# A recurrence's additions on GpSimd, and first-layer products on VectorE

## The chip, the cores and the metric

One core of a Trainium2 chip runs the whole program in one launch. The metric is the device time in microseconds (us). The engines are TensorE (PE, matmuls; PEld is its weight load), VectorE (DVE), ScalarE (ACT), GpSimd (POOL) and SyncE (SP, which here only issues DMAs). They run side by side, each in its own order, and wait for one another by semaphores.

## The reference, cut to what matters

Two layers over `x` of shape (4, 512, 128): batch 4, 512 tokens, 128 channels. Each layer is `x + s * silu(ffn(xn))`. In the first layer `s` comes from a recurrence over the tokens, and the feed-forward part begins with a small attention over the batch of 4 (16 heads of 8 channels), followed by a router and 8 experts; in the second layer `s` comes from attention over blocks of the sequence.

```python
xn = _layernorm(x, axis=-1)
px = einsum('btc,dc->btd', xn, W_state) + b_state
def step(state, inp):                 # 512 times, one after the other
    p_t, g_t = inp
    state = tanh(p_t + state)
    return (state, g_t * state)
...
hn = layernorm(xn, ln1_w, ln1_b)      # the first layer's ffn
q, k, v = split(hn @ in_proj_w.T + in_proj_b)
probs = softmax(where(causal, q.k / sqrt(8), -inf))   # over the batch of 4
x1 = xn + (probs @ v) @ out_proj_w.T + out_proj_b
gates = top-2 of softmax(layernorm(x1) @ router_w.T)
y = sum over 8 experts of gate * gelu(h @ w1) @ w2
x = x + s * silu(x1 + y)
```

## The kernel before, in words

The 512 tokens lie in 4 chunks of 128 (on the partitions); a chunk holds the 4 batch entries. The program has three stages.

**First stage.** Normalization, the projections to `px` and to q, k, v, the small attention, its output projection, a second normalization and the router's top two, chunk by chunk. PE projects and transposes. DVE evacuates q, k, v (`heads`), reduces the score products (`att_scores`), normalizes the softmax (`att_probs`) and sums the weighted values (`att_values`). POOL forms the products q*k (`qk_products`) and p*v (`pv_products`), adds a bias (`plus_bias`) and takes the power -0.5 of the variances (`deviation`, `second_norm`).

**Expert stage.** 32 units, one for each of 8 experts and 4 chunks: 2 matmuls of 512 columns, 4 Gelu halves on ACT, 8 matmuls of 128 columns, 4 accumulations on DVE. `prep` then mixes a finished chunk with its slice of the recurrence and normalizes it for the second layer.

**Second layer.** q and k projections (PE, with the evacuation of k on DVE, `k_copy`, to which POOL's sums `positions_of` are added), a policy that chooses experts, and attention over blocks in 8 units of 256 tokens.

**The recurrence** (the chain) runs beside the first two stages. A step is one addition of 128x4 numbers, `px[t] + state[t-1]`, on DVE (line 1325, into PSUM), and one tanh on ACT (line 902, from PSUM). Each waits for the other by `chain_sum` and `chain_state`. The chain also sets the order of the work: DVE takes up other work between two additions, in pieces, from a generator `side()` with a budget `FREE_US` for each step; `until(t)` and `pause` hold that generator back to a step. ACT does its other work after the step that a table names: `XNT_STEP`, `PX_STEP` (copies of the transposed input and of `px`), `ATT_EXP_STEP` (the softmax's exponentials), `ATTT_STEP`, `H2T_STEP` (copies of transposed attention and of the second normalization), `ROUTER_EXP_STEP`, and `MOE_STEP` with `MOE_PERIOD = 9`: unit i's Gelus follow step `MOE_STEP + 9*i`. After step 511, PE turns the last quarter of the states (`turn_state(3)`), and only behind that in its order come the second layer's projections. POOL's order behind the first stage is: halving of `w_out` and of a row, `positions_of(0)`, then for each chunk `deviation(2, c)` and a bias sum.

The chain on DVE, in the kernel before:

```python
nc.vector.tensor_tensor(bank[0][:, 0:B], px[:, t // P, :, t % P], prev, ALU.add).then_inc(chain_sum, 1)
slot[0] = t
budget = min(budget + FREE_US, FREE_US)
while budget > 0.12:
    spent = next(work, None)
```

Of the kernel before, what the change touches and what calls it, by code (L numbers as in the profile page):

```python
# [50 lines left out]
XNT_STEP = (0, 19, 28, 37)  # L51
PX_STEP = (0, 27, 35, 46)
ATT_EXP_STEP = (53, 69, 88, 105)
ATTT_STEP = (98, 120, 143, 168)
H2T_STEP = (134, 151, 174, 194)
ROUTER_EXP_STEP = 204
MOE_STEP = 207
# [3 lines left out]
FREE_US = 0.3  # L61
# [14 lines left out]
def build(nc, ins, out):  # L76
    with ExitStack() as ctx:
# [38 lines left out]
        exps = sb("exps", P, B)  # L116

# [15 lines left out]
        zero_state = sb("zero_state", P, B)  # L133

# [58 lines left out]
        pool = sem("pool_step")  # L193
# [187 lines left out]
        def _(gp):  # L381
            nc.gpsimd.memset(ident[:], 0.0).then_inc(ident_zero, 1)
            nc.gpsimd.memset(exps[:], -0.5).then_inc(consts, 1)
            gp.wait_ge(ident_zero, 1)
# [5 lines left out]
            gp.wait_ge(consts, 3)  # L390

            steps = [0]

            def own(ins_):
                steps[0] += 1
                ins_.then_inc(pool, 1)
                gp.wait_ge(pool, steps[0])
# [5 lines left out]
            def second_norm(c):  # L403

                gp.wait_ge(rstd_ready, c + 1)
                own(nc.gpsimd.tensor_tensor(again[:, c, :], mv[:, 0, c, :, 1], rstd[:, 0, c, :], ALU.mult))
                own(nc.gpsimd.tensor_tensor(again[:, c, :], again[:, c, :], rstd[:, 0, c, :], ALU.mult))
                own(nc.gpsimd.tensor_scalar(again[:, c, :], again[:, c, :], EPS, None, ALU.add))
                nc.gpsimd.tensor_tensor(again[:, c, :], again[:, c, :], exps[:], ALU.pow).then_inc(again_ready, 1)
# [5 lines left out]
            second_norm(0)  # L415
            for c in range(1, CH):
                deviation(0, c)
                if c >= 2:
                    second_norm(c - 1)
            second_norm(CH - 1)  # L420

            def qk_products(c):

                gp.wait_ge(misc_free, MISC_AT[("qkv", c, B - 1)] + 1)
                n = 0
                for s in range(B):
                    q = qkv[:, c, s:s + 1, 0:D].broadcast_to([P, s + 1, D])
                    ins_ = nc.gpsimd.tensor_tensor(prod[:, c, n:n + s + 1, :], q, qkv[:, c, 0:s + 1, D:2 * D], ALU.mult)
                    n += s + 1
                ins_.then_inc(qk_prod, 1)  # L430

            def pv_products(c):
                gp.wait_ge(prob_ready, c + 1)
                n = 0
                for s in range(B):
                    for u in range(s + 1):
                        prb = sc[:, c, s, u, :].unsqueeze(2).broadcast_to([P, H0, HD0])
                        dst = att[:, c, 0, :] if s == 0 else prod[:, c, n, :]
                        ins_ = nc.gpsimd.tensor_tensor(
                            dst.rearrange("p (h d) -> p h d", h=H0), prb,  # L440
                            qkv[:, c, u, 2 * D:3 * D].rearrange("p (h d) -> p h d", h=H0), ALU.mult)
                        n += 1
                ins_.then_inc(pv_prod, 1)

            def plus_bias(c):
                gp.wait_ge(normed, c + 1)
                nc.gpsimd.tensor_tensor(
                    xnb[:, c], xn_tok[:, c], rows0[:, 3 * D:4 * D].unsqueeze(1).broadcast_to([P, B, D]),
                    ALU.add).then_inc(xnb_ready, 1)

            plus_bias(0)
            plus_bias(1)
            plus_bias(2)
            qk_products(0)
            plus_bias(3)
            qk_products(1)
            qk_products(2)
            pv_products(0)
            qk_products(3)
            pv_products(1)  # L460
            pv_products(2)
            deviation(1, 0)
            pv_products(3)
            deviation(1, 1)
            deviation(1, 2)
            deviation(1, 3)
# [51 lines left out]
        def _(pe):  # L518
# [60 lines left out]
            pe.wait_ge(consts, 11)  # L579
# [253 lines left out]
        def _(act):  # L833
# [59 lines left out]
            act.wait_ge(consts, 3)  # L893
# [77 lines left out]
        def _(dve):  # L971
# [8 lines left out]
            def stats_of(ln, c, src, b):  # L980
                own(nc.vector.bn_stats(stats[:, ln, c, b, :], src[:, c, b, :]))
# [16 lines left out]
            def ln_stats(ln, c, src):  # L998

                for b in range(B):  # L1000
                    stats_of(ln, c, src, b)
                    yield 0.2
                base = count[0] - B
                for b in range(B):
                    last = aggr_of(ln, c, b, base + b + 1)
# [5 lines left out]
            def norm(ln, c, src, dst):  # L1011

                dve.wait_ge(rstd_ready, ln * CH + c + 1)
                for b in range(B):
                    ins_ = nc.vector.tensor_scalar(dst[:, c, b, :], src[:, c, b, :], mv[:, ln, c, b, 0:1],  # L1015
                                                   rstd[:, ln, c, b:b + 1], ALU.subtract, ALU.mult)
                    if b == B - 1:
                        ins_.then_inc(normed, 1)
                        if ln == 0 and c:
                            assert slot[0] < XNT_STEP[c], (c, slot)  # L1020
# [4 lines left out]

            dve.wait_ge(d_x[0], 16)
# [4 lines left out]
            dve.wait_ge(d_early, N_EARLY)  # L1031

            def until(t):
                while slot[0] < t:
                    yield None

            def prep(c, meanwhile=None):
# [4 lines left out]
                for i in parts:  # L1042
                    m = own(nc.vector.scalar_tensor_tensor(out=flat(x1[:, c, i]), in0=flat(tz[:, c, i]), scalar=1.0,
                                                           in1=flat(x1[:, c, i]), op0=ALU.add, op1=ALU.mult))
                    yield 0.34
                for h, i in enumerate(parts):
                    dve.wait_ge(vec, m - 1 + h)
                    own(nc.vector.scalar_tensor_tensor(out=flat(mix[:, c, i]), in0=flat(tg[:, c, i]), scalar=1.0,
                                                       in1=flat(x1[:, c, i]), op0=ALU.add, op1=ALU.mult))
                    yield 0.34  # L1050
                dve.wait_ge(sT_ready, c + 1)
                for h, i in enumerate(parts):
                    dve.wait_ge(vec, m + 1 + h)

                    own(nc.vector.scalar_tensor_tensor(out=flat(mix[:, c, i]), in0=turn_bank(c)[:, h * 256:(h + 1) * 256],
                                                       scalar=0.25, in1=flat(mix[:, c, i]), op0=ALU.mult, op1=ALU.mult))
                    yield 0.34
                dve.wait_ge(vec, m + 4)
                dve.sem_inc(sT_free, 1)
                for i in parts:  # L1060
                    own(nc.vector.tensor_tensor(flat(x_tok[:, c, i]), flat(x_tok[:, c, i]), flat(mix[:, c, i]), ALU.add))
                    yield 0.34
                dve.wait_ge(vec, m + 6)
# [28 lines left out]

            def att_scores(c):

                dve.wait_ge(qk_prod, c + 1)
# [442 lines left out]
```

## Time and profile before

| what | value |
|---|---|
| median of 3 runs | 539.54 us (537.52 to 540.66) |
| the profiled execution's own time | 537.7 us |
| its span in the trace | 535.9 us |
| busy: PE, DVE, ACT, POOL | 397.7, 315.6, 223.9, 130.7 us |
| the chain of waits by engine | PE 39%, DVE 36%, ACT 14%, issue 7% |
| the costliest group | tanh of the recurrence, line 902: 512 times, 91.0 us busy, 121.2 us idle before it |

A trace counts from the span's start. Busy time is when an engine executes; idle time before an instruction is put down to the one that released it. A share over the whole span mixes the three stages, so each is read by itself.

### The profile page before, as it was taken

The numbers are of one execution on the slowest core, as the hardware profiler recorded it, in microseconds if no ns is written. First come the engines' busy times: TensorE is split into PE (matmuls) and PEld (weight loads), VectorE is DVE, ScalarE is ACT, GpSimd is POOL, SyncE is SP. The second block draws the span as 40 slices with busy tenths as digits, with TensorE's granted clock in tenths as the row PEclk, the third lists the DMA queues.
The fourth block names the chain that finished last, engine by engine and source line by source line (L and its number), as shares of the span: only waits on it lengthen the run. The fifth ranks groups of instructions, "written<-read, shape, count | busy, mean of one in ns | idle before, by whom it ended". The sixth has DMA issues, their size and how long they took to land.

```text
span 535.9 us, 13294 instructions
## 1 busy us (share of the span) xinstructions
PE 397.7 (74%) x5284; PEld 299.6 (56%) x5284; DVE 315.6 (59%) x1110; ACT 223.9 (42%) x910; POOL 130.7 (24%) x180
## 2 busy tenths in 40 slices
PE   3673025746699998999666097989798989888955
PEld 1331014643575665666464046787778777868754
DVE  2898888887466687877776018344445353535320
ACT  2533334433766666666531054234243424333312
POOL 3582653052000000010010004213151315223141
PEclk9786556656799999999979589899999999999979
DMA  7800000000000000000001810253434343443330
GB/s 243 334 1 0 1 0 1 1 0 0 2 1 1 1 1 1 2 2 1 2 1 32 166 38 1 55 115 80 95 79 93 81 92 80 92 97 74 95 77 11
DMA packets 44049, 27.45 MB, mean 51 GB/s; under 512 B 35411, under 2 KB 40531, under 8 KB 43475
## 3 DMA queue, kind: packets, MB, share of 16 engines
q1 hardware_dynamic: 43986, 26.60, 20.3%
q8 instruction: 41, 0.67, 0.5%
q14 instruction: 22, 0.17, 0.1%
HBM read 17.16 MB, written 9.44 MB: 50 GB/s over the span
## 4 chain that ended last, share of the span: by engine, by line
PE 39%; DVE 36%; ACT 14%; issue 7%; DMA 2%; SPq 1%; POOL 1%; DVEq 0%; ACTq 0%; POOLq 0%
DVE bank L1325 13%; PE bank L683 8%; PE bank L747 6%; ACT state L902 6%; DVE x L1293 6%; PE bank L758 6%; PE bank L692 5%; ACT heads_words L888 4%; PE bank L719 3%; PE bank L729 3%; DVE z_tok L1015 2%; PE bank L793 2%; DVE heads_words L1088 2%; PE bank L528 1%; PE bank L551 1%
## 5 line engine op out<-in xcount | busy, mean ns | idle before, releaser
L902 ACT ACTIVATE state<-bank 128x4 f32<-128x4 f32 x512 | 91.0, 178 | 121.2 <-DVE bank L1325 120.6
L1325 DVE TENSOR_TENSOR bank<-px,state 128x4 f32<-128x4 f32 x511 | 105.6, 207 | 53.6 <-ACT state L902 46.0
L636 PEld LDWEIGHTS bank<-w,heads_words 128*128 128x128 f32 x512 | 61.7, 196 | 36.9 <-ACT heads_words L888 35.1
L636 PE MATMUL bank<-w,heads_words 128*128 128x128 f32 x512 | 66.4, 284 | 14.1 <-ACT heads_words L888 12.7
L683 PE MATMUL bank<-xn2T,w_qkv 128*64 128x128 f32 x1024 | 61.9, 281 | 3.8 <-DVE heads_words L1346 2.6
L626 PE MATMUL bank<-hnT,w 128*128 128x512 f32 x128 | 63.4, 621 | 0.3 <-issue 0.3
L683 PEld LDWEIGHTS bank<-xn2T,w_qkv 128*64 128x64 f32 x1024 | 58.3, 142 | 7.0 <-DVE heads_words L1346 2.9
L1361 DVE TENSOR_REDUCE sums_words<-bank 128x128 f32<-128x512 f32 x32 | 20.2, 683 | 56.7 <-PE bank L719 56.7
L493 POOL TENSOR_TENSOR sums_words<-sums_words,own_token 128x512 f32<-128x512 f32 x32 | 34.0, 1093 | 68.8 <-DVE sums_words L1377 68.8
L401 POOL TENSOR_TENSOR rstd<-var,exps 128x4 f32<-128x4 f32 x12 | 12.2, 1018 | 155.1 <-DVE var L989 155.1
L888 ACT ACTIVATE heads_words<-bank 128x256 f32<-128x256 f32 x128 | 48.6, 380 | 1.0 <-PE bank L626 0.9
L1293 DVE SCALAR_TENSOR_TENSOR x<-bank,gates,x 128x128 f32<-128x128 f32 x128 | 44.2, 345 | 0.0
L915 ACT ACTIVATE heads_words<-bank,bqk 128x128 f32<-128x128 f32 x128 | 35.7, 372 | 18.3 <-PE bank L683 18.3
L935 ACT COPY sums_words<-bank 128x512 f32<-128x512 f32 x32 | 18.0, 587 | 51.5 <-PE bank L729 51.5
L502 POOL TENSOR_TENSOR hnT<-hnT,x 128x128 f32<-128x128 f32 x16 | 10.4, 653 | 113.7 <-DVE hnT L1392 113.7
L758 PE MATMUL bank<-w_out,z_tok 64*64 64x128 f32 x1024 | 32.1, 270 | 7.5 <-issue 6.4
L747 PE MATMUL bank<-sums_words,w 64*64 64x64 f32 x1024 | 34.5, 224 | 1.7 <-ACT sums_words L935 1.7
L747 PEld LDWEIGHTS bank<-sums_words,w 64*64 64x64 f32 x1024 | 31.1, 137 | 6.5 <-ACT sums_words L935 3.7
L758 PEld LDWEIGHTS bank<-w_out,z_tok 64*64 64x64 f32 x1024 | 29.2, 133 | 9.0 <-issue 7.7
L626 PEld LDWEIGHTS bank<-hnT,w 128*128 128x128 f32 x128 | 23.3, 202 | 18.1 <-issue 13.8
L955 ACT ACTIVATE sums_words<-sums_words 128x512 f32<-128x512 f32 x8 | 5.0, 631 | 64.3 <-DVE sums_words L1369 64.3
L1346 DVE TENSOR_TENSOR heads_words<-bank,early_words 128x512 f32<-128x512 f32 x32 | 22.0, 689 | 16.4 <-PE bank L683 16.3
(136 smaller groups left out, 567.2 us busy)
## 6 DMA issues: line engine op xcount, KB each, us to landing
v_by_token<-xn_tok SPq DMA_DIRECT2D x16, 512.0 KB, 5.7
w<-v_by_token SPq DMA_DIRECT2D x64, 128.0 KB, 3.6
w<-in_w SPq DMA_DIRECT2D x2, 1024.0 KB, 8.7
w_qkv<-in_w_qkv SPq DMA_DIRECT2D x1, 1536.0 KB
ew<-in_experts SPq DMA_DIRECT2D x4, 257.5 KB, 2.9
x_tok<-in_x SPq DMA_DIRECT2D x4, 256.0 KB, 4.1
w_out<-in_w_out SPq DMA_DIRECT2D x1, 1024.0 KB
out_x<-hnT SPq DMA_DIRECT2D x8, 128.0 KB, 2.1
```

Source lines behind the costliest of these rows:

```text
L493: nc.gpsimd.tensor_tensor(pex[:, j, r].rearrange("p n (a g t) -> p (n a g) t", a=2, t=TB), sc1[:, j, r].rearrange("p n g -> p (n g)").unsq ...
L626: pe.matmul(bank[1 + n % 4][:], w1[:, (e * F + f * P):(e * F + (f + 1) * P)], h2T[:, c].rearrange("p b t -> p (b t)"), start=True, stop=Tr ...
L636: mm = pe.matmul(bank[5 + i % 2][:, b * D:(b + 1) * D], hg[:, (FT * i + f) % 4, b * P:(b + 1) * P], w2[:, e, f, :], start=(f == 0 and b == ...
L683: mm = pe.matmul(RING[use % 4][j * HD1:(j + 1) * HD1, n * P:(n + 1) * P], w_qkv[:, part, h * HD1:(h + 1) * HD1], xc(u, j), start=(n == 0), ...
L692: pe.matmul(RING[n][:], xc(u, j), w_qkv[:, 2, half * 512:(half + 1) * 512], start=True, stop=True).then_inc(v_ready, 1)
L747: mm = pe.matmul(O[r][top][j * HD1:(j + 1) * HD1, (2 * n + c) * COLS:(2 * n + c + 1) * COLS], vb[u % 2][rows, i, :], ptT[rows, j, n, c * C ...
L758: mm = pe.matmul(PR[j][top * 64:(top + 1) * 64, 0:D], onT[rows, h, top * 64:(top + 1) * 64], w_out[rows, h, :], start=(h == 0), stop=(h == ...
L888: o = nc.scalar.activation(hg[:, n % 4, cols], bank[1 + n % 4][:, cols], ACT.Gelu)
L902: nc.scalar.activation(state[:, t // P, :, t % P], bank[0][:, 0:B], ACT.Tanh).then_inc(chain_state, 1)
L915: q = nc.scalar.activation(qT[:, :, h * TB:(h + 1) * TB], RING[2 * quad % 4][:, n * P:(n + 1) * P].rearrange("p (i t) -> p i t", t=TB), AC ...
L1293: ins_ = nc.vector.scalar_tensor_tensor(out=x1[:, c, b, :], in0=bank[5 + i % 2][:, b * D:(b + 1) * D], scalar=gates[:, c * B + b, e:e + 1] ...
L1325: nc.vector.tensor_tensor(bank[0][:, 0:B], px[:, t // P, :, t % P], prev, ALU.add).then_inc(chain_sum, 1)
```

## The change

The chain's addition goes from DVE to POOL, in a plain loop over the 512 steps, and writes SBUF (`chain_in`, two slots) in place of PSUM; ACT's tanh reads it from there. POOL's powers are done after fixed steps of that loop (`FIRST_POW_STEP` and so on); those of chunks 1 to 3 of the first normalization and of `second_norm` are joined to instructions of 128x12. `qk_products`, `pv_products` (10 instructions for a chunk become 4), `plus_bias` and the small products of `second_norm` go from POOL to DVE. DVE has no chain, no budget and no `until` left and runs `side()` straight through. The tables of steps have other numbers; the expert stage begins at step 165 in place of 207. POOL's `w_out` halving, `positions_of` and bias sums now stand behind its last addition, and so does `deviation(2, 3)`.

```diff
-ATT_EXP_STEP = (53, 69, 88, 105)
...
-MOE_STEP = 207
+XNT_STEP = (0, 30, 36, 42)
...
+ATT_EXP_STEP = (43, 56, 73, 91)
...
+MOE_STEP = 165
...
-FREE_US = 0.3
+FIRST_POW_STEP = 13
+AGAIN_POW_STEP = 18
+LN1_POW_STEP = (99, 115, 130, 148)
+LN2_POW_STEP = (310, 382, 455, None)
...
+            gp.wait_ge(copied, 2)
+            for t in range(T):
+                if t == 0:
+                    prev = zero_state[:]
+                else:
+                    gp.wait_ge(chain_state, t)
+                    prev = state[:, (t - 1) // P, :, (t - 1) % P]
+                if t and t % P == 0:
+                    gp.wait_ge(copied, COPY_AT[("px", t // P)] + 1)
+                nc.gpsimd.tensor_tensor(chain_in[:, t % 2, 0:B], px[:, t // P, :, t % P], prev,
+                                        ALU.add).then_inc(chain_sum, 1)
+                side(t)
...
             for c in range(CH):
-                deviation(2, c)
+                if c == CH - 1:
+                    deviation(2, c)
                 gp.wait_ge(normed, 2 * CH + c + 1)
...
-                nc.scalar.activation(state[:, t // P, :, t % P], bank[0][:, 0:B], ACT.Tanh).then_inc(chain_state, 1)
+                nc.scalar.activation(state[:, t // P, :, t % P], chain_in[:, t % 2, 0:B], ACT.Tanh).then_inc(chain_state, 1)
...
             def until(t):
-                while slot[0] < t:
-                    yield None
+                return
+                yield None
...
+            def qk_products(c):
+
+                dve.wait_ge(misc_free, MISC_AT[("qkv", c, B - 1)] + 1)
+                n = 0
+                for s in range(B):
+                    q = qkv[:, c, s:s + 1, 0:D].broadcast_to([P, s + 1, D])
+                    ins_ = nc.vector.tensor_tensor(prod[:, c, n:n + s + 1, :], q, qkv[:, c, 0:s + 1, D:2 * D], ALU.mult)
...
-            work = side()
-            budget = 0.0
-            for t in range(T):
...
+            for _ in side():
                 pass
```

Three places where the order of instructions moves, as the built programs hold it.

On DVE, in the first stage, behind the evacuation of the second chunk's q, k, v (`heads_words` holds q, k, v and the products; `early_words` the scores). Before:

```order
L1088 SCALAR_TENSOR_TENSOR heads_words<-bank,again,early_words 128x384
L1325 TENSOR_TENSOR bank<-px,state 128x4 x2
L1098 TENSOR_REDUCE early_words<-heads_words 128x16
L1325 TENSOR_TENSOR bank<-px,state 128x4
L1098 TENSOR_REDUCE early_words<-heads_words 128x32
```

And now:

```order
L1080 SCALAR_TENSOR_TENSOR heads_words<-bank,again,early_words 128x384 x4
L1091 TENSOR_TENSOR heads_words<-heads_words 128x128
L1091 TENSOR_TENSOR heads_words<-heads_words 128x256
L1091 TENSOR_TENSOR heads_words<-heads_words 128x384
L1091 TENSOR_TENSOR heads_words<-heads_words 128x512
L1119 TENSOR_REDUCE early_words<-heads_words 128x16
L1119 TENSOR_REDUCE early_words<-heads_words 128x32
```

The chain's additions between the pieces are gone, and the products stand there in their place.

On POOL, at the start (`rstd`, `again`: the powers). Before:

```order
L401 TENSOR_TENSOR rstd<-var,exps 128x4 x2
L406 TENSOR_TENSOR again<-mv,rstd 128x4
L407 TENSOR_TENSOR again<-again,rstd 128x4
L408 TENSOR_SCALAR again<-again 128x4
L409 TENSOR_TENSOR again<-again,exps 128x4
```

And now:

```order
L442 TENSOR_TENSOR chain_in<-px,zero_state 128x4
L442 TENSOR_TENSOR chain_in<-px,state 128x4 x13
L412 TENSOR_TENSOR rstd<-var,exps 128x12
L442 TENSOR_TENSOR chain_in<-px,state 128x4 x5
L405 TENSOR_TENSOR again<-again,exps 128x12
L442 TENSOR_TENSOR chain_in<-px,state 128x4 x81
L400 TENSOR_TENSOR rstd<-var,exps 128x4
```

The powers now stand in the same queue as the chain's additions, between them.

On POOL, behind the first stage (`w_out`, `rows`: halvings; `early_words<-pos,bqk`: `positions_of`; `px<-xnT,rows`: the bias sums of the second layer). Before:

```order
L469 TENSOR_SCALAR w_out<-w_out 128x2048
L470 TENSOR_SCALAR rows<-rows 128x128
L472 TENSOR_TENSOR early_words<-pos,bqk 128x2048
L401 TENSOR_TENSOR rstd<-var,exps 128x4
L483 TENSOR_TENSOR px<-xnT,rows 128x512
```

And now:

```order
L442 TENSOR_TENSOR chain_in<-px,state 128x4 x56
L447 TENSOR_SCALAR w_out<-w_out 128x2048
L448 TENSOR_SCALAR rows<-rows 128x128
L450 TENSOR_TENSOR early_words<-pos,bqk 128x2048
L462 TENSOR_TENSOR px<-xnT,rows 128x512 x3
L400 TENSOR_TENSOR rstd<-var,exps 128x4
L462 TENSOR_TENSOR px<-xnT,rows 128x512
```

The two halvings, the positions and three bias sums come between the last addition of the chain and the last chunk's power.

## Rows read from the trace of the kernel before

**Rows 1.** windows of all engines, by stage: us of busy time (instructions), clock, DMA share, GB/s.

```profile
12.50:135.10 122.60, 59.37 (x187) 39.69 (x186) 104.12 (x402) 47.80 (x242) 54.51 (x82) 0.64 0.10 40
135.10:271.30 136.20, 119.58 (x652) 82.46 (x652) 99.07 (x500) 88.30 (x447) 5.61 (x5) 0.97 0.00 1
271.30:535.90 264.60, 214.62 (x4438) 175.59 (x4438) 109.94 (x197) 84.84 (x216) 65.70 (x70) 0.94 0.34 74
```

**Rows 2.** window of line 1325 alone, the recurrence's addition on DVE, first stage.

```profile
12.50:135.10 122.60, 51.71 (x209) 0.64 0.10 40
```

**Rows 3.** timeline, the recurrence undisturbed near its end: start, duration, engine, line, shape.

```profile
266.90 0.17 DVE L1325 TENSOR_TENSOR bank<-px,state 128x4 f32<-128x4 f32 x1 [0.24 <-ACT state L902]
267.11 0.18 ACT L902 ACTIVATE state<-bank 128x4 f32<-128x4 f32 x1 [0.24 <-DVE bank L1325]
267.31 0.17 DVE L1325 TENSOR_TENSOR bank<-px,state 128x4 f32<-128x4 f32 x1 [0.24 <-ACT state L902]
```

**Rows 4.** timeline, small dependent GpSimd (POOL) instructions near the start.

```profile
19.64 0.20 POOL L406 TENSOR_TENSOR again<-mv,rstd 128x4 f32<-128x4 f32 x1
19.91 0.20 POOL L407 TENSOR_TENSOR again<-again,rstd 128x4 f32<-128x4 f32 x1
20.20 0.23 POOL L408 TENSOR_SCALAR again<-again 128x4 f32<-128x4 f32 x1
...
25.83 0.32 POOL L408 TENSOR_SCALAR again<-again 128x4 f32<-128x4 f32 x1
```

**Rows 5.** groups by line and shape, ScalarE (ACT): the same function and shape, other source.

```profile
L902 ACT ACTIVATE state<-bank 128x4 f32<-128x4 f32 x512 | 91.0, 178 | 121.2 <-DVE bank L1325 120.6
...
L894 ACT ACTIVATE zero_state<-zero_state 128x4 f32<-128x4 f32 x1 | 0.2, 206 | 0.0
```

**Rows 6.** timeline, where DVE and GpSimd run at the same time.

```profile
27.23 0.61 DVE L1088 SCALAR_TENSOR_TENSOR heads_words<-bank,again,early_words 128x384 f32<-128x384 f32 x1
27.25 1.27 POOL L447 TENSOR_TENSOR sums_words<-xn_tok,early_words 128x512 f32<-128x512 f32 x1
...
125.89 3.60 POOL L472 TENSOR_TENSOR early_words<-pos,bqk 128x2048 f32<-128x2048 f32 x1 [5.55 <-DVE lg L1167]
126.04 3.48 DVE L1325 TENSOR_TENSOR bank<-px,state 128x4 f32<-128x4 f32 x1
...
263.07 0.16 DVE L989 TENSOR_SCALAR var<-mv 128x4 f32<-128x4 f32 x1
263.32 1.02 POOL L401 TENSOR_TENSOR rstd<-var,exps 128x4 f32<-128x4 f32 x1 [22.79 <-DVE var L989]
263.41 0.17 DVE L1325 TENSOR_TENSOR bank<-px,state 128x4 f32<-128x4 f32 x1 [0.17 <-ACT state L902]
...
358.78 0.80 DVE L1369 TENSOR_TENSOR sums_words<-sums_words,m 128x512 f32<-128x512 f32 x1
358.99 0.91 POOL L502 TENSOR_TENSOR hnT<-hnT,x 128x128 f32<-128x128 f32 x1
```

**Rows 7.** groups by line and shape, DVE: the experts' accumulation; a subtraction of two SBUF operands.

```profile
L1293 DVE SCALAR_TENSOR_TENSOR x<-bank,gates,x 128x128 f32<-128x128 f32 x128 | 44.2, 345 | 0.0
...
L1107 DVE TENSOR_TENSOR early_words<-early_words,mx 128x256 f32<-128x256 f32 x4 | 1.7, 425 | 0.0
```

**Rows 8.** timeline, from the recurrence's last tanh to the policy's first matmul.

```profile
271.11 0.18 ACT L902 ACTIVATE state<-bank 128x4 f32<-128x4 f32 x1 [0.24 <-DVE bank L1325]
...
277.95 1.02 POOL L401 TENSOR_TENSOR rstd<-var,exps 128x4 f32<-128x4 f32 x1 [5.03 <-DVE var L989]
...
286.86 0.28 PE L775 MATMUL bank<-xn2T,w_p 128*128 128x4 f32 x2
```

**Rows 9.** groups by line and shape, GpSimd: what is queued there behind the recurrence.

```profile
L472 POOL TENSOR_TENSOR early_words<-pos,bqk 128x2048 f32<-128x2048 f32 x4 | 14.4, 3608 | 10.6 <-DVE lg L1167 5.5 <-DVE heads_words L1346 5.0
...
L469 POOL TENSOR_SCALAR w_out<-w_out 128x2048 f32<-128x2048 f32 x1 | 5.4, 5385 | 0.1
L483 POOL TENSOR_TENSOR px<-xnT,rows 128x512 f32<-128x512 f32 x4 | 5.1, 1269 | 24.7 <-DVE xnT L1015 24.7
```

More of the change, by code:

```diff
@@ L389, in _ @@
                 nc.gpsimd.memset(falling[:, e:e + 1], float(E - e)).then_inc(consts, 1)
[L390 to L397, printed above, removed]
+            gp.wait_ge(consts, 12)
             def deviation(ln, c):
@@ L414, in _ @@
             nc.gpsimd.memset(early_words[:, 0:CH * B * B * H0], MASKED).then_inc(consts, 1)
[L415 to L466, printed above, removed]
+            second_deviation(0, 1)
+            def side(t):
+                if t == FIRST_POW_STEP:
+                    first_deviations()
+                if t == AGAIN_POW_STEP:
+                    second_deviation(1, CH - 1)
+                for c in range(CH):
+                    if t == LN1_POW_STEP[c]:
+                        deviation(1, c)
+                    if t == LN2_POW_STEP[c]:
+                        deviation(2, c)
@@ L478, in _ @@
             for c in range(CH):
-                deviation(2, c)
+                if c == CH - 1:
+                    deviation(2, c)
                 gp.wait_ge(normed, 2 * CH + c + 1)
@@ L998, in ln_stats @@
             def ln_stats(ln, c, src):
+                done = []
                 for b in range(B):
-                    stats_of(ln, c, src, b)
+                    done.append(stats_of(ln, c, src, b))
                     yield 0.2
-                base = count[0] - B
                 for b in range(B):
-                    last = aggr_of(ln, c, b, base + b + 1)
+                    last = aggr_of(ln, c, b, done[b])
                     if b % 2:
@@ L1091, in heads, with pv_products @@
                     yield 0.47
+            def qk_products(c):
[4 more added lines that the diff above has]
+                    ins_ = nc.vector.tensor_tensor(prod[:, c, n:n + s + 1, :], q, qkv[:, c, 0:s + 1, D:2 * D], ALU.mult)
+                    n += s + 1
+                    if s < B - 1:
+                        yield 0.15 + 0.13 * (s + 1)
+                ins_.then_inc(qk_prod, 1)
+                yield 0.7
+            def pv_products(c):
+                dve.wait_ge(prob_ready, c + 1)
+                n = 0
+                for s in range(B):
+                    prb = sc[:, c, s, 0:s + 1, :].unsqueeze(3).broadcast_to([P, s + 1, H0, HD0])
+                    dst = att[:, c, 0:1, :] if s == 0 else prod[:, c, n:n + s + 1, :]
+                    ins_ = nc.vector.tensor_tensor(
+                        dst.rearrange("p u (h d) -> p u h d", h=H0), prb,
+                        qkv[:, c, 0:s + 1, 2 * D:3 * D].rearrange("p u (h d) -> p u h d", h=H0), ALU.mult)
+                    n += s + 1
+                    if s < B - 1:
+                        yield 0.15 + 0.13 * (s + 1)
+                ins_.then_inc(pv_prod, 1)
+                yield 0.7
             def att_scores(c):
+                yield from qk_products(c)
                 dve.wait_ge(qk_prod, c + 1)
@@ L1125, in att_values @@
             def att_values(c):
+                yield from pv_products(c)
                 dve.wait_ge(pv_prod, c + 1)
@@ L1185, in side @@
                     yield from ln_stats(0, c, x_tok)
-                    if c >= 2:
-                        yield from norm(0, c - 1, x_tok, xn_tok)
-                yield from pause(2)
-                yield from norm(0, CH - 1, x_tok, xn_tok)
                 yield from heads(0)
+                for c in range(1, CH):
+                    yield from norm(0, c, x_tok, xn_tok)
+                    if c == 1:
+                        yield from again_variance(1, CH - 1)
+                for c in range(CH):
+                    yield from plus_bias(c)
                 yield from heads(1)
@@ L1311, in side @@
                         yield from evac_xn2T(c - 2)
-            work = side()
-            budget = 0.0
-            for t in range(T):
-                if t == 0:
-                    dve.wait_ge(consts, 3)
-                    prev = zero_state[:]
-                    dve.wait_ge(copied, 2)
-                else:
-                    dve.wait_ge(chain_state, t)
-                    prev = state[:, (t - 1) // P, :, (t - 1) % P]
-                if t and t % P == 0:
-                    dve.wait_ge(copied, COPY_AT[("px", t // P)] + 1)
-                nc.vector.tensor_tensor(bank[0][:, 0:B], px[:, t // P, :, t % P], prev, ALU.add).then_inc(chain_sum, 1)
-                slot[0] = t
-                budget = min(budget + FREE_US, FREE_US)
-                while budget > 0.12:
-                    spent = next(work, None)
-                    if spent is None:
-                        break
-                    budget -= spent
-            slot[0] = 10 ** 6
-            for _ in work:
+            for _ in side():
                 pass
```

92 lines of the change are left out of this document (56 added, 36 removed).

## The prediction, made before the changed kernel was run

> **What bounds the kernel now.** The first view is the busy time by stage [rows 1]. The recurrence's last tanh starts at 271.11 and takes 0.18 [rows 8], so the chain ends at 271.3 us, about half of the span. In the expert stage (from 135.1) PE is busy 119.6 of 136.2 us, and the chain runs through the whole of it: the two end together. Behind 271.3 lie 264.6 us that the change leaves as they are but for their first 20 us. PE's second-layer projections stand behind its transposition of the last states, so those 264.6 us begin when the chain ends. The end of the program is therefore the end of the chain plus a constant, and the question is when step 511 is done.
>
> The second view is the window of the chain's additions alone [rows 2]: 51.7 us in the first stage. DVE was busy 104.1 us in the first stage [rows 1], so its other work there is 52.4 us.
>
> The third is the timeline of an undisturbed step [rows 3]: addition 0.17, 0.04 until ACT starts, tanh 0.18, 0.02 until DVE starts, 0.41 to 0.42 us in all. The chain began at 12.5, where the first window starts [rows 1], and needed 271.3 - 12.5 = 258.8 us for 512 steps, 0.505 each; about 0.09 of each step was DVE's other work. This is what the change can give back. What it must not do is make the undisturbed step longer.
>
> **The step on GpSimd.** No row shows an addition of the chain on POOL, nor ACT releasing POOL. The nearest rows are POOL's products of 128x4 that wait for one another by semaphores [rows 4]: 0.20 each, and 0.27 and 0.29 from start to start, so wake-up and product take 0.28 and the wake-up alone 0.08. DVE's variance, done at 263.23, let POOL start at 263.32 [rows 6], 0.09 later: the same. ACT now reads SBUF. Tanh of 128x4 is 178 ns from PSUM and 206 ns in the one instance from SBUF [rows 5]. POOL releasing ACT is not shown; I take the 0.04 that DVE needs. The step is then 0.28 + 0.04 + 0.206 = **0.526 us**, 0.11 longer than the undisturbed one on DVE and 0.02 longer than the old mean with all its disturbance. Ends: with DVE's wake-up of 0.02 and the tanh at 0.178, 0.20 + 0.02 + 0.04 + 0.178 = 0.44; with the slowest small POOL instruction of rows 4 (0.32), 0.32 + 0.09 + 0.04 + 0.206 = 0.66. I stay at 0.526, whose parts have the nearest rows.
>
> At 128x4 the row gives POOL 0.20 against DVE's 0.17, little more. The Trainium skill (GPSIMD Engine Reference, section 4.1, Engine selection) has two-input elementwise work about 2x slower on GpSimd, which speaks against this change: with 0.34 for the addition the step would be 0.67.
>
> **What else stands in POOL's queue.** The powers are between the additions. One of 128x4 takes 1.02 [rows 6]; POOL is idle 0.526 - 0.20 = 0.33 in each step anyway, so each holds the chain for 0.70. Four fall in the first stage, three later. The two of 128x12 are not in the trace. Between the product's 0.20 and the power's 1.02 lie 0.82 for 4 columns, so 12 columns make 0.20 + 2.46 = 2.66 (ends: 1.02 if the cost is per instruction, 3.06 if it is three instructions), less 0.33: 2.33 each.
>
> DVE and POOL get in each other's way. An addition on DVE stood for 3.48 while POOL summed 128x2048 for 3.60, and POOL's product of 128x128, started at 358.99, ended only at 359.90, behind DVE's 0.80 us operation on two SBUF operands [rows 6]. An operation of DVE that reads PSUM ran its 0.61 next to POOL's 1.27 unharmed, and a power of 1.02 left DVE's addition at 0.17 [rows 6]. So the chain is held by DVE's operations with two SBUF operands. In the expert stage these are six in `prep` for each of three chunks, 0.42 each [rows 7]: on average 0.5 x 0.42 x 0.42 / 0.526 = 0.17, so 18 x 0.17 = 3.0 us. The accumulations read PSUM and count nothing; if they did count, that is a rival below.
>
> The Trainium skill (SBUF - State Buffer, section Who interferes with whom) says that the one which starts first holds the shared ports for its whole instruction. By that the nine powers inside the chain would hold DVE too, up to 9 x 1.02 = 9.2 us more; the power at 263.32 [rows 6] did not, so the sum has nothing for it.
>
> **The first stage, up to step 165.** The chain alone would need 12.5 + 165 x 0.526 + 2 x 2.33 + 4 x 0.70 = 106.8. DVE has its 52.4 us and what comes to it: q*k and p*v are 10 blocks of 128 columns for each chunk, at 0.425 for two blocks [rows 7] 2.1 us, eight times 17; four bias sums of 512 columns 3.4; together 20. That is 12.5 + 73 = 85 if it never waited. But the two wait for each other, as the order rows show: DVE's scores stand behind the second `heads`, whose projection needs the copies of `xnT` up to step 36, at 12.5 + 36 x 0.526 + 4.7 = 36. Some 3 us for PE, 4 x 0.61 for `heads` [rows 6] and about 4.5 for products and reductions end at 46 to 48, and ACT's first exponential stands at step 43, which the chain could reach at 40: 8 us of waiting. Smaller waits of that kind (the transposed attention, the powers of the second normalization, DVE's operations on two SBUF operands) I put at 5. So step 165 at **120** (ends 107, the chain alone, and 135, the old start of the expert stage, as DVE is rid of 51.7 us and gets 20).
>
> **The rest of the chain.** 347 steps x 0.526 = 182.5, three powers 2.1, contention 3.0: 187.6, so the chain ends at 120 + 187.6 = **307.6**, 36.3 later than now. A unit of the experts gets 9 x 0.526 = 4.7 us and PE needs 119.6 / 32 = 3.7 [rows 1], so PE doesn't bound it. The expert stage ends at step 165 + 288 + 20 = 473; the 39 steps behind it run almost alone.
>
> **Behind the chain.** Until now POOL did its halving of `w_out` (5.4) and `positions_of` (3.6) early, hidden by the chain. Now they, and three bias sums of 1.27, stand between the last addition and `deviation(2, 3)` [rows 9]: 12.8, and the power 1.02 makes 13.8 us behind the last tanh; it now ends at 278.97 [rows 8], 7.7 behind it. From there to the policy's matmul at 286.86 are 7.9, of which 1 to 2 fall away, as half of the k evacuations are done by then. So that matmul comes 13.8 + 6.8 = 20.6 behind the chain, where it is 15.6 now: +5 (ends 3 and 7; a gain is excluded, since the normalization needs that power).
>
> **The sum.** 36.3 + 5 = +41.3 on the span of 535.9: 577.2. The profiled execution took 537.7, 1.8 more than its span: 579.0. The median, 539.54, is 1.8 above that execution; on its scale I say **581 us**, slower by 7.7%.
>
> **The rivals.**
> - *The step is as short as DVE's (not slower).* If POOL wakes like DVE and the tanh costs the same from SBUF, the step is 0.44. With the first stage at the chain's best, 107, the chain ends at 107 + 347 x 0.44 + 5 = 265, 6 earlier, and with +5 behind it the time is 538 to 539, no change; below a step of 0.43 it is faster, so far as the first stage really is 107. For it: the additions are 0.20 against 0.17. Against it: the 0.27 to 0.29 from start to start [rows 4]. Chance 0.10, half of it faster by over 0.5% (about what a measurement of this kernel can tell from no change).
> - *POOL is much slower in the chain.* With a step of 0.66 the first stage ends near 132, the chain at 132 + 229 + 5 = 366, and the time is 539.5 + 94.7 + 5 = 639. For it: one small instruction of 0.32 [rows 4]. Against it: the others. Chance 0.08. The Trainium skill's factor of two (above) would give about the same time.
> - *The experts' accumulations hold POOL too.* 128 of them at 0.345 [rows 7], each 0.5 x 0.345 x 0.345 / 0.526 = 0.11: 14 us more, 595. Against it: the 0.61 next to 1.27 [rows 6]. Chance 0.08.
>
> That the addition stays on DVE is no rival: the order rows show it on POOL.
>
> **How the numbers follow.** The forecast has 0.74. Its own spread: a step of 0.46 and the first stage at 116 end the chain at 281 and give 553; a step of 0.60 and 127 end it at 340 and give 613. The range 553 to 615 holds the forecast and the third rival, and leaves out the first and the second, 0.18. Faster 0.05, same 0.05, slower 0.90.
>
> **What would show it.** In the changed profile: the spacing of the tanhs where nothing else runs (0.53; 0.42 would make the first rival right), the first Gelu at about 120, Gelu groups 4.7 us apart with PE idle between them, the last tanh near 308, DVE idle in the expert stage, `w_out`'s halving right behind the last addition, and 20.6 us from the last tanh to the policy's matmul. The prediction is wrong if the step is under 0.45, or if something in the first stage makes the chain wait far beyond 13 us.

## The result and the profile after

The changed kernel took 589.64 us (588.79 to 591.58, 4 runs) against 539.85 for the kernel before in the same comparison: ratio 1.094, 95% interval 1.090 to 1.098, slower by 9.4%. The forecast was 581, slower by 7.7%. The profiled execution has a span of 588.2 us, 52.3 more than before.

The first view is the busy time of all engines in the three stages, as in [rows 1]: up to the first Gelu, up to the end of the recurrence, and behind it (us of busy time and instructions by engine in the order PE, PEld, DVE, ACT, POOL, then clock, DMA share, GB/s).

```profile
12.40:130.78 118.38, 54.12 (x185) 36.08 (x185) 76.58 (x232) 45.85 (x201) 48.84 (x173) 0.64 0.10 41
130.78:316.45 185.67, 124.16 (x660) 83.54 (x658) 56.79 (x205) 110.89 (x490) 75.32 (x349) 0.91 0.00 1
316.45:588.20 271.75, 216.81 (x4434) 176.57 (x4434) 108.48 (x189) 84.37 (x215) 77.32 (x75) 0.93 0.34 72
```

The first stage is 4.2 us shorter than before (118.4 for 122.6), though it now ends at step 165 and not at step 207; the expert stage is 49.5 longer (185.7 for 136.2), what lies behind 7.2 longer (271.75 for 264.6). In the expert stage no engine is busy for more than 125 of 186 us.

The second view is the page's chain of waits by engine.

```profile
PE 34%; POOL 23%; ACT 22%; issue 11%; DVE 6%; DMA 2%; SPq 1%; POOLq 0%; ACTq 0%; DVEq 0%
```

DVE was 36% of it and is 6%; POOL was 1% and is 23%. The recurrence has moved, and it is still the bound.

The third is the timeline of a step with nothing else around it, the counterpart of [rows 3].

```profile
300.30 0.20 POOL L442 TENSOR_TENSOR chain_in<-px,state 128x4 f32<-128x4 f32 x1 [0.32 <-ACT state L881]
300.54 0.21 ACT L881 ACTIVATE state<-chain_in 128x4 f32<-128x4 f32 x1 [0.31 <-POOL chain_in L442]
300.82 0.20 POOL L442 TENSOR_TENSOR chain_in<-px,state 128x4 f32<-128x4 f32 x1 [0.32 <-ACT state L881]
```

Addition 0.20, 0.04 until ACT starts, tanh 0.21, 0.07 until POOL starts again: 0.52. In the median over the steps it is 0.524, where the prediction's sum from rows of other instructions was 0.526.

The page's groups by line show what the two lines of the recurrence and DVE's accumulations cost.

```profile
L442 POOL TENSOR_TENSOR chain_in<-px,state 128x4 f32<-128x4 f32 x511 | 112.6, 220 | 178.6 <-ACT state L881 178.6
L881 ACT ACTIVATE state<-chain_in 128x4 f32<-128x4 f32 x512 | 106.7, 208 | 131.7 <-POOL chain_in L442 125.3
L1319 DVE SCALAR_TENSOR_TENSOR x<-bank,gates,x 128x128 f32<-128x128 f32 x128 | 36.0, 344 | 79.3 <-PE bank L615 79.3
```

The addition is 220 ns in the mean where its shortest and its median are 204: the difference, 511 x 0.016 = 8 us, lies in additions that began while DVE was at other work and took up to 1.91. DVE's accumulations (344 ns, as before) are preceded by 79.3 us of idle time. That is what DVE gained, at a place where nobody waits for it.

**The ledger.** An undisturbed step is 0.524 - 0.417 = 0.107 longer, 54.8 us over 512 steps. Everything else that lengthened the chain was 258.8 - 512 x 0.417 = 45.3 us before and is 304.0 - 512 x 0.524 = 35.7 now (from 12.4 to 316.45). So the change took 9.6 us of disturbance away and paid 54.8 for it: +45.2 at the chain's end, against 271.3. Behind the chain the policy's matmul comes 5.1 later, and the rest of the program took 2.0 more (251.1 for 249.1; in the ten profiled executions of this document it lies between 249.1 and 254.7, so 2.0 says little).

### The profile page after: what moved, and what is told of

Its sections match the earlier page's. It is cut to its first block, busy times and chain, and to the rows that moved or that the text cites. A ratio compares the mean times of both kernels' runs of the same rounds, so it can differ in the third digit from the quotient of the medians.

```text
span 588.2 us, 13264 instructions
## 1 busy us (share of the span) xinstructions
PE 399.2 (68%) x5284; PEld 298.1 (51%) x5284; DVE 245.4 (42%) x640; ACT 244.1 (41%) x910; POOL 205.8 (35%) x617
## 4 chain that ended last, share of the span: by engine, by line
PE 34%; POOL 23%; ACT 22%; issue 11%; DVE 6%; DMA 2%; SPq 1%; POOLq 0%; ACTq 0%; DVEq 0%
POOL chain_in L442 18%; ACT state L881 17%; PE bank L726 6%; PE bank L662 6%; PE bank L737 5%; PE bank L671 5%; PE bank L698 3%; PE bank L708 3%; PE bank L772 2%; POOL rstd L400 1%; PE bank L524 1%; PE bank L536 1%; PE bank L779 1%; DMA v_by_token<-xn_tok 1%; ACT heads_words L894 1%
## 5 line engine op out<-in xcount | busy, mean ns | idle before, releaser
L442 POOL TENSOR_TENSOR chain_in<-px,state 128x4 f32<-128x4 f32 x511 | 112.6, 220 | 178.6 <-ACT state L881 178.6
L881 ACT ACTIVATE state<-chain_in 128x4 f32<-128x4 f32 x512 | 106.7, 208 | 131.7 <-POOL chain_in L442 125.3
L615 PE MATMUL bank<-w,heads_words 128*128 128x128 f32 x512 | 68.4, 289 | 33.0 <-ACT heads_words L867 33.0
L1319 DVE SCALAR_TENSOR_TENSOR x<-bank,gates,x 128x128 f32<-128x128 f32 x128 | 36.0, 344 | 79.3 <-PE bank L615 79.3
L662 PE MATMUL bank<-xn2T,w_qkv 128*64 128x128 f32 x1024 | 63.2, 285 | 5.9 <-DVE heads_words L1351 4.7
L481 POOL TENSOR_TENSOR hnT<-hnT,x 128x128 f32<-128x128 f32 x16 | 10.5, 654 | 114.2 <-DVE hnT L1397 114.2
L867 ACT ACTIVATE heads_words<-bank 128x256 f32<-128x256 f32 x128 | 46.9, 366 | 0.1
L737 PEld LDWEIGHTS bank<-w_out,z_tok 64*64 64x64 f32 x1024 | 29.2, 133 | 10.3 <-issue 9.0
L671 PE MATMUL bank<-w_qkv,xn2T 128*128 128x512 f32 x64 | 31.2, 633 | 0.0
L1351 DVE TENSOR_TENSOR heads_words<-bank,early_words 128x512 f32<-128x512 f32 x32 | 21.8, 688 | 18.2 <-PE bank L662 14.3
```

The source lines that it names most:

```text
L442: nc.gpsimd.tensor_tensor(chain_in[:, t % 2, 0:B], px[:, t // P, :, t % P], prev, ALU.add).then_inc(chain_sum, 1)
L615: mm = pe.matmul(bank[5 + i % 2][:, b * D:(b + 1) * D], hg[:, (FT * i + f) % 4, b * P:(b + 1) * P], w2[:, e, f, :], start=(f == 0 and b == ...
L662: mm = pe.matmul(RING[use % 4][j * HD1:(j + 1) * HD1, n * P:(n + 1) * P], w_qkv[:, part, h * HD1:(h + 1) * HD1], xc(u, j), start=(n == 0), ...
L671: pe.matmul(RING[n][:], xc(u, j), w_qkv[:, 2, half * 512:(half + 1) * 512], start=True, stop=True).then_inc(v_ready, 1)
L737: mm = pe.matmul(PR[j][top * 64:(top + 1) * 64, 0:D], onT[rows, h, top * 64:(top + 1) * 64], w_out[rows, h, :], start=(h == 0), stop=(h == ...
L867: o = nc.scalar.activation(hg[:, n % 4, cols], bank[1 + n % 4][:, cols], ACT.Gelu)
```

## The experiments

Two theories. Mine: the end of the recurrence sets the end of the program, and the step on GpSimd is the price. The other: the time went elsewhere, into the first stage's waits, the early expert stage or the queue behind the chain. The times are compared with the kernel before on the same chip (539.85 to 540.41).

**The expert stage at its old place.** `e1_experts_late`:

```diff
-MOE_STEP = 165
+MOE_STEP = 204
-LN2_POW_STEP = (310, 382, 455, None)
+LN2_POW_STEP = (349, 421, 494, None)
```

> The changed kernel with the expert stage begun at step 204 in place of 165 (and the three powers inside it 39 steps later), all else as it is. Theory (the recurrence bounds, and the expert stage ends 39 steps ahead of it): the last tanh stays at about 316 us and the time at 588 to 592. Rival (the early start of the expert stage is worth something): the end moves by 39 x 0.524 = 20 us, to about 610.

592.8 us, ratio 1.095 (1.088 to 1.102). The table load ahead of the first Gelu moved from 129.48 to 151.55, and the last tanh stayed. The line's own view gives shortest, median and longest duration, and the first and last start:

```profile
L881 ACT ACTIVATE state<-chain_in x512: 193/209/213, 12.8 to 317.2; 128x4 f32<-128x4 f32 x171
```

It starts at 317.2 and did at 316.24. 22 us of earlier expert work are worth nothing: the stage only waits for the recurrence at its other end. The time lies 0.8 us above the 588 to 592 that I gave; the runs of the two kernels overlap (588.8 to 595.4 and 588.8 to 591.6), and the trace has the difference behind the policy's first matmul (254.7 us from there for 251.1). Why is open.

**The recurrence without waits for DVE.** `e2_steps_stretched`, on top of that:

```diff
-XNT_STEP = (0, 30, 36, 42)
+XNT_STEP = (0, 32, 40, 48)
...
-ATT_EXP_STEP = (43, 56, 73, 91)
+ATT_EXP_STEP = (66, 87, 104, 123)
...
-LN1_POW_STEP = (99, 115, 130, 148)
+LN1_POW_STEP = (132, 151, 169, 187)
```

(the other tables likewise, up to `ROUTER_EXP_STEP = 200` and `AGAIN_POW_STEP = 22`)

> The changed kernel with the expert stage at step 204 and every earlier step of ScalarE's and GpSimd's tables moved so that it falls at the same time as now, without the recurrence waiting for VectorE. Theory (the recurrence lost about 20 of its 117 us before step 165 to waits for VectorE's results): step 204 is reached at about 129 us instead of 150, the last tanh comes near 297, the time is 567 to 575. Rival (VectorE's work sets the first stage, and what the recurrence gains there it gives back in later waits): 586 to 592.

579.03 us, ratio 1.073 (1.067 to 1.080).

```profile
L881 ACT ACTIVATE state<-chain_in x512: 195/209/212, 12.9 to 302.5; 128x4 f32<-128x4 f32 x171
```

The last tanh is 13.8 us earlier, not 19, and the time is above the range that I gave. Step 165 is reached at 113.5 instead of 129.3, but two of the powers (0.6 each) then still lie ahead. Step 204, behind all of them in both, comes at 136.6 where it came at 151.3 in `e1_experts_late`: the waits were worth 14.7. I had said 129, with too little for the powers and for the additions that DVE's work lengthens (8.5 us in all up to step 165). The direction and most of the size bear the theory out; the rival, no change, is out.

**GpSimd's queue behind the chain.** `e3_tail_reordered`:

```diff
-            gp.wait_ge(d_late, N_LATE)
-            nc.gpsimd.tensor_scalar(w_out[:], w_out[:], 0.5, None, ALU.mult).then_inc(halved, 1)
-            nc.gpsimd.tensor_scalar(rows1[:, 0:D], rows1[:, 0:D], 0.5, None, ALU.mult).then_inc(halved, 1)
...
             positions_of(0)
+            deviation(2, CH - 1)
             for c in range(CH):
-                if c == CH - 1:
-                    deviation(2, c)
```

(the two halvings then stand behind this loop)

> The changed kernel with GpSimd's queue behind the last addition in another order: positions first, then the last power, then the bias sums, the two halvings last. Theory: the policy's first matmul comes 14 to 16 us behind the last tanh instead of 20.7, the time falls by 5 to 7 us, to 583 to 585. Rival (the projections on TensorE bound this stretch anyway): 588 to 591.

585.83 us, ratio 1.085 (1.077 to 1.093), just above the 583 to 585 that I gave. The two intervals, this one and that of the changed kernel, overlap, so the time alone doesn't show the gain, and the place is read from the traces. Timeline of the changed kernel behind its last addition:

```profile
316.17 5.37 POOL L447 TENSOR_SCALAR w_out<-w_out 128x2048 f32<-128x2048 f32 x1
316.24 0.21 ACT L881 ACTIVATE state<-chain_in 128x4 f32<-128x4 f32 x1 [0.31 <-POOL chain_in L442]
321.52 0.53 POOL L448 TENSOR_SCALAR rows<-rows 128x128 f32<-128x128 f32 x1
322.01 3.61 POOL L450 TENSOR_TENSOR early_words<-pos,bqk 128x2048 f32<-128x2048 f32 x1
325.58 3.72 POOL L462 TENSOR_TENSOR px<-xnT,rows 128x512 f32<-128x512 f32 x3
329.26 1.03 POOL L400 TENSOR_TENSOR rstd<-var,exps 128x4 f32<-128x4 f32 x1
...
337.13 0.28 PE L754 MATMUL bank<-xn2T,w_p 128*128 128x4 f32 x2
```

And with the other order:

```profile
316.93 3.61 POOL L447 TENSOR_TENSOR early_words<-pos,bqk 128x2048 f32<-128x2048 f32 x1
317.01 0.21 ACT L881 ACTIVATE state<-chain_in 128x4 f32<-128x4 f32 x1 [0.31 <-POOL chain_in L442]
322.62 1.02 POOL L400 TENSOR_TENSOR rstd<-var,exps 128x4 f32<-128x4 f32 x1 [2.08 <-DVE var L968]
...
331.93 0.28 PE L754 MATMUL bank<-xn2T,w_p 128*128 128x4 f32 x2
```

From the end of the last tanh to the policy's matmul it is 337.13 - 316.45 = 20.7 and 331.93 - 317.22 = 14.7 (15.6 in the kernel before). In the first the power starts right behind three bias sums; in the second they come after it, it waits for DVE's variance alone, and the matmul comes 6.0 us earlier. Of these, 2.5 are gone at the end: from that matmul on this execution took 253.6 for 251.1.

**The tanh's source alone.** `e4_before_from_sbuf`, the kernel before with

```diff
-                nc.vector.tensor_tensor(bank[0][:, 0:B], px[:, t // P, :, t % P], prev, ALU.add).then_inc(chain_sum, 1)
+                nc.vector.tensor_tensor(chain_in[:, t % 2, 0:B], px[:, t // P, :, t % P], prev, ALU.add).then_inc(chain_sum, 1)
```

and the tanh reading `chain_in`.

> The kernel before, with VectorE writing the sum of the recurrence to SBUF and ScalarE's tanh reading it there. Theory (of the 0.107 us by which a step is longer on GpSimd, 0.03 is the tanh's SBUF source, the rest GpSimd's addition and wake-up): the undisturbed step goes from 0.417 to about 0.445, the last tanh from 271 to 280 to 286, the time to 549 to 555. Rival (TensorE bounds the expert stage, so that a step longer by 0.03 is hidden there): 540 to 545. If the source costs nothing: 540.

549.23 us, ratio 1.017 (1.009 to 1.025). Timeline of undisturbed steps on DVE, now through SBUF:

```profile
272.80 0.17 DVE L1326 TENSOR_TENSOR chain_in<-px,state 128x4 f32<-128x4 f32 x1 [0.27 <-ACT state L903]
273.25 0.17 DVE L1326 TENSOR_TENSOR chain_in<-px,state 128x4 f32<-128x4 f32 x1 [0.28 <-ACT state L903]
273.69 0.17 DVE L1326 TENSOR_TENSOR chain_in<-px,state 128x4 f32<-128x4 f32 x1 [0.28 <-ACT state L903]
```

A step is 0.445 (273.69 - 272.80, halved), the tanh 209 ns in the median instead of 178, the last tanh starts at 280.4. So of the 0.107, 0.03 belong to the tanh's source, and 0.08 to GpSimd: 0.03 to 0.04 for the longer addition, 0.05 for its later wake-up. Over 512 steps 0.028 would make 14.3 us; the last tanh came 9.3 later and the time is 1.7% longer, so a part of it was hidden, I take it in steps that wait for DVE's other work anyway; that isn't shown.

**The additions on GpSimd in the expert stage alone.** `e6_experts_alone_gpsimd`, the kernel before with

```diff
-            for t in range(T):
+            for t in range(MOE_STEP):
```

on DVE, the same addition on GpSimd for the steps from 207 on, into `chain_in`, with the powers of the second layer's normalization at steps 352, 424 and 497, and `prep` and `ln_stats` as the changed kernel has them (they name the instruction that they wait for, instead of counting back).

> The kernel before, with the additions on GpSimd from step 207 on only; first stage, tables and products as in the kernel before. Theory (the price is the step of 0.524 against 0.446 in the mean): step 207 stays at 133.6, the last tanh comes at 133.6 + 305 x 0.524 + 6 for powers, contention and table load = 299, the time is 564 to 570. Rival (the changed kernel lost its time in the first stage, by waits, and VectorE freed of the additions pays for a longer step here): 540 to 550.

565.77 us, ratio 1.046 (1.042 to 1.051).

```profile
L914 ACT ACTIVATE state<-chain_in x305: 196/209/212, 133.5 to 298.3; 128x4 f32<-128x4 f32 x153
L914 ACT ACTIVATE state<-bank x207: 177/178/212, 12.7 to 133.0; 128x4 f32<-128x4 f32 x104
```

The last tanh at 298.3 was worked out as 299, and the time lies in the theory's range; the rival (540 to 550) is out. With the first stage untouched, GpSimd's additions behind step 207 make 27 of the 45 us, their powers and all that DVE gains included. The rest is lost ahead of it: the changed kernel reaches step 207 at 152.5 instead of 133.6, 18.9 later.

**The other half.** `e8_first_stage_gpsimd`: the stretched steps, the additions on GpSimd below step 204,

```diff
-            for t in range(T):
+            for t in range(MOE_STEP):
...
+                src = chain_in[:, t % 2, 0:B] if t < MOE_STEP else bank[0][:, 0:B]
```

and from step 204 on DVE's loop with its budget, as the kernel before has it; GpSimd's queue as in the next kernel but one.

> The changed kernel with stretched steps, with the additions on GpSimd up to step 204 and on VectorE, into PSUM and between its other work as in the kernel before, from there on; GpSimd's queue behind the first stage as in the kernel with the late halving. Theory (in the first stage the two ways take the same time, step 204 at 136.6; the loss is all in the 308 steps behind it): the last tanh at 136.6 + 308 x 0.446 = 274, the time 540 to 545. Rival (the products on VectorE cost the later stage too): 555 or more.

544.13 us, ratio 1.006 (1.004 to 1.009).

```profile
L884 ACT ACTIVATE state<-bank x308: 172/177/180, 135.9 to 276.0; 128x4 f32<-128x4 f32 x154
L884 ACT ACTIVATE state<-chain_in x204: 196/209/212, 12.8 to 133.1; 128x4 f32<-128x4 f32 x102
```

Step 204 comes at 135.9 and the last tanh at 276.05, 2 us later than worked out; the time lies in the theory's range, and the rival (555 or more) is out: the 308 steps from 204 on take 140.1 us, where the kernel before takes 139.5 (271.11 - 131.64). But the first stage isn't equal. Step 200 comes at 131.6 here, at 129.6 in the kernel before and at 121.1 in `e5_before_late_halving` below, where the halving and the positions are as far out of the way as here. With the waits tuned away, the additions on GpSimd and the products on DVE still lose 10.5 us of 121 there; what the kernel before loses in its place are the two instructions that e5 moves.

**Both repairs of the changed kernel.** `e7_stretched_and_tail` has the edits of e2 and e3.

> The changed kernel with the stretched steps and the reordered queue of GpSimd together. Theory (the two gains lie one behind the other): the last tanh at 302 to 303, the policy's matmul 14.7 behind it, 571 to 575. Rival (one hides in the other): 578 to 580.

568.27 us, ratio 1.052 (1.048 to 1.056); last tanh at 300.3, the policy's matmul at 317.18, 16.7 behind its end where I had 14.7. The time is below the range that I gave: the gains add, and the last tanh came 2.2 us earlier than in e2. GpSimd's additions in e2 and then here show where:

```profile
L442 POOL TENSOR_TENSOR chain_in<-px,state x511: 198/203/2602, 13.2 to 302.2; 128x4 f32<-128x4 f32 x171
L442 POOL TENSOR_TENSOR chain_in<-px,state x511: 201/204/752, 13.1 to 300.0; 128x4 f32<-128x4 f32 x171
```

In e2 an addition stood 2.60 us beside DVE's four bias sums and another 1.79 beside four products of q and k; here the first place cost one addition of 0.44, the second three of 0.38, 0.48 and 0.29. Up to step 165 that and the smaller cases make 8.5 us in e2 and 5.1 here. Both kernels have the same tables of steps and the same order on DVE, so 2 to 3 us of the gain are luck in how the two engines met. What is left over the kernel before, 29.2 us at the last tanh, is the longer step (54.8) less the disturbance that is gone.

**The kernel before, without GpSimd in DVE's way.** `e5_before_late_halving`:

```diff
-            nc.gpsimd.tensor_scalar(w_out[:], w_out[:], 0.5, None, ALU.mult).then_inc(halved, 1)
-            nc.gpsimd.tensor_scalar(rows1[:, 0:D], rows1[:, 0:D], 0.5, None, ALU.mult).then_inc(halved, 1)
...
-            positions_of(0)
             for c in range(CH):
+                if c == CH - 1:
+                    positions_of(0)
                 deviation(2, c)
```

(the halvings again behind this loop)

> The kernel before, with GpSimd's two halvings moved behind its second-layer bias sums and its first positions moved to just ahead of the last power. Theory (in the kernel before the 5.4 us halving and the 3.6 us positions each held VectorE, and with it the recurrence, for nearly their whole length): the last tanh comes 8 to 9 us earlier, near 262.5, and the time is 529 to 534. Rival (TensorE, busy 119.6 of the 136 us of the expert stage, takes over as the bound): 535 to 538. If the recurrence did not bind at all: 540.

532.36 us (530.35 to 534.26), ratio 0.987 (0.984 to 0.990): faster than both kernels.

```profile
L904 ACT ACTIVATE state<-bank x512: 172/178/212, 12.7 to 261.7; 128x4 f32<-128x4 f32 x171
```

The last tanh starts 9.4 us earlier, and step 207 comes at 125.1 instead of 133.6: the two instructions of 5.4 and 3.6 us had held the recurrence for about their length. The 3.48 us addition of [rows 6] shows it for the second of them, and the timeline of the kernel before for the first:

```profile
114.38 5.51 DVE L1015 TENSOR_SCALAR z_tok<-x,mv,rstd 128x128 f32<-128x128 f32 x1
114.43 5.38 POOL L469 TENSOR_SCALAR w_out<-w_out 128x2048 f32<-128x2048 f32 x1
...
119.99 0.18 ACT L902 ACTIVATE state<-bank 128x4 f32<-128x4 f32 x1 [5.34 <-DVE bank L1325]
```

An operation of DVE that takes 0.34 elsewhere stood 5.51, though it began first, and the tanh waited 5.34. The changed kernel has both instructions behind the chain too. By the ledger it took 9.6 us of disturbance away; this move alone, with the recurrence left on DVE, takes 9.4. Behind the chain this order isn't free: the policy's matmul is 278.67 - 261.9 = 16.8 behind it, 1.2 more than before.

## Why the prediction came out as it did

- **What bounds.** Right: e1 moves 22 us of expert work and the last tanh by 0.9, and e4 adds 0.03 to each step and the time goes the same way.
- **The step.** 0.526 said, 0.524 measured. All four parts were taken from neighbouring instructions, and each held. That wake-up and addition must be read from start to start was the point: the durations alone, 0.20 against 0.17, hide the 0.05 of later wake-up. The Trainium skill (GPSIMD Engine Reference, section 4.1, Engine selection) has two-input work about 2x slower on GpSimd; the traces agree for a large operation (the bias sum of 128x512 took 1.27 us on GpSimd [rows 6] and takes 0.69 on DVE now) and at 128x4 in the sign only, with 204 ns against 0.17 us.
- **The powers.** Those of 128x12 took 2.27 and 2.30 where I had 2.66, those of 128x4 held the chain for 0.6 in the expert stage where I had 0.70. Near enough. The powers didn't hold DVE where the trace can show it: DVE's 128x512 sum of two SBUF operands that began 0.7 us before a power's end ran its 0.69 (below), and DVE's operations on two SBUF operands beside the powers at 87.86 and 98.51 ran the 0.42 to 0.68 that they take without one (the second power itself took 1.19 for 1.01). By the Trainium skill (SBUF - State Buffer, section Who interferes with whom) DVE's work on two SBUF operands contends with a GpSimd instruction that reads SBUF, for a pair of ports that is locked; at these powers the trace doesn't agree. (The 9.2 us that I gave for it priced all nine powers at 1.02, also the two long ones.)
- **The first stage: the step that failed.** Step 165 at 120 said, 129.3 measured. The first exponential made ACT wait as forecast (7.9 for 8), in part by luck: both ends of the wait came 4 us later than said, 43.9 and 51.8. The term "smaller waits of that kind I put at 5" was mis-sized: with 106.8 for the chain alone, 22.5 us were lost where I had 13, so it measured 14.5. These are the waits far beyond 13 us that the prediction itself named as a sign of being wrong, though the time stayed in its range. ACT's waits stand in its timeline:

```profile
37.19 0.47 ACT L823 ACTIVATE px<-bank,cols 128x256 f32<-128x256 f32 x1 [1.44 <-PE bank L524]
...
51.81 0.42 ACT L853 ACTIVATE early_words<-early_words 128x256 f32<-128x256 f32 x1 [7.86 <-DVE early_words L1128]
...
62.96 0.42 ACT L853 ACTIVATE early_words<-early_words 128x256 f32<-128x256 f32 x1 [2.50 <-DVE early_words L1128]
```

The first exponential is the 7.86. The second waited 2.50, where I had nothing; three copies of `px` waited 1.1 to 1.4 each for PE, as the first row shows for one, and a copy of `hnT` 1.2; a power of the second normalization stood in GpSimd's queue 1.2 for DVE's variance (at 108.63); and additions on GpSimd beside DVE's work were longer by 6.3 in all in this stage. e2 takes most of the waits away and gets 14.7 us at step 204.
- **The rest of the chain.** 187.6 from step 165 said; 316.45 - 129.26 = 187.2 measured. That two sizes in it were off and nearly cancel is luck: longer additions made 1.6 where I had 3.0, and the sum had nothing for the load of the Gelu's table on ACT, which stood 1.28 us between two tanhs:

```profile
129.26 0.21 ACT L881 ACTIVATE state<-chain_in 128x4 f32<-128x4 f32 x1 [0.31 <-POOL chain_in L442]
129.48 1.28 ACT L867 ACT_TABLE_LOAD   x1
130.78 0.38 ACT L867 ACTIVATE heads_words<-bank 128x256 f32<-128x256 f32 x1
131.06 0.20 ACT L881 ACTIVATE state<-chain_in 128x4 f32<-128x4 f32 x1
```

The units of the experts are 4.72 us apart, as PE's timeline shows:

```profile
153.07 2.05 PE L615 MATMUL bank<-w,heads_words 128*128 128x128 f32 x16 [0.94 <-ACT heads_words L867]
154.96 1.88 PE L605 MATMUL bank<-hnT,w 128*128 128x512 f32 x4
157.79 2.05 PE L615 MATMUL bank<-w,heads_words 128*128 128x128 f32 x16 [0.94 <-ACT heads_words L867]
```

PE works 3.8 of each 4.7 us and waits 0.94 for ACT. The accumulations didn't hold POOL: the 70 additions beside one took 205 ns in the mean and 208 at most, so the third rival is out.
- **Behind the chain.** 20.6 said, 20.7 measured, with the power's end 13.8 behind the last tanh as said; e3 shows that the order of GpSimd's queue makes it.
- **The sum.** The span is 588.2 where 577.2 was forecast, 11.0 more. At step 165 the chain was 9.3 late (129.3 for 120), at its end 8.9 (316.45 for 307.6); the policy's matmul came 0.1 later behind it, and the part behind that took the remaining 2.0, which the forecast had as unchanged. So most of the miss is the first stage's. That the median is only 8.6 above the 581 comes from the 3.6 us that I put between span and median; here it was 1.4. The rival of a short step is out by the 0.524, that of a step of 0.66 too. (The time given for the first of them was too long in any case: its 107 for the first stage has the step of 0.526 in it; with 0.44 the chain alone makes about 93.)

## What to carry to other kernels

In a loop of two engines that wait for each other, the price of moving one half is the whole round trip: the operation, the reader's other source, and both wake-ups, read from start to start of dependent instructions; 0.1 us in each of 512 steps outweighed 45 us of disturbance of which only 10 went away. Before freeing the engine of a recurrence, look for the few long instructions of its neighbour that hold it: moving two of them gained 1.3%. And work that was hidden beside a loop isn't hidden any more when its engine gets the loop: see what is queued behind the last step, and who waits for the end of that queue.

## What was not expected of the hardware

An addition of GpSimd was held by several operations of DVE on end, not just by the rest of one. Timeline of both engines in the changed kernel:

```profile
24.00 2.30 POOL L405 TENSOR_TENSOR again<-again,exps 128x12 f32<-128x12 f32 x1
...
25.62 2.49 DVE L1192 TENSOR_TENSOR sums_words<-xn_tok,early_words 128x512 f32<-128x512 f32 x4
26.26 1.91 POOL L442 TENSOR_TENSOR chain_in<-px,state 128x4 f32<-128x4 f32 x1
```

The addition of 128x4 began when the power was done, at 26.26, and ended at 28.17, when DVE's four bias sums (25.62 to 28.11) were through: it got in between none of those that were left. The prediction had counted half of one operation, 0.21 for one of 0.42. In the products of q and k it did once get in between, and stood 0.49; e2 and e7 show both outcomes at one and the same place. What decides between the two is open. Moving the products alone to DVE, with the recurrence left there, wasn't tried.
